# Routed expert layer: upward weights fetched for each row tile and used as the stationary operand

## The edit

w1 and w3 are no longer kept whole in SBUF. The sync engine reads each tile's expert and fetches its w1 and w3 (2 x 256 KB) into one of three buffers. They are now stationary, in pieces of 128 x 128, and the turned rows (128 columns) move, so that the product comes out with features along partitions. The four transposes of a tile and ScalarE's copy are gone, the downward product of a tile comes one step of the loop after its upward one instead of two, its output alternates between two banks, and the first rows are turned within the shared part. The sync engine's y loads and output stores are put between the weight fetches. w2 stays whole in SBUF.

```diff
-        w13 = sb("w13", [P, E, 2, F])
+        wt = sb("wt", [P, 3, 2, F])
@@ sync engine
-            for j, w in enumerate((w1_d, w3_d)):
-                sp.dma_start(w13[:, :, j, :], w.rearrange("e d f -> d e f")).then_inc(q["l_we"], 16)
+            def load_weights(b, j):
+                n = RT * b + j
+                e = sp.value_load(owner[0:1, b, j:j + 1], min_val=0, max_val=E - 1)
+                if n >= 3:
+                    sp.wait_ge(q["r_up"], n - 2)
+                for k, w in enumerate((w1_d, w3_d)):
+                    sp.dma_start(wt[:, n % 3, k, :], w[bass.ds(e, 1), :, :].rearrange("e d f -> d (e f)")).then_inc(w_in[n % 3], 16)
...
+            store_rows(0)
+            sp.wait_ge(q["m_owner"], 1)
+            for j in range(RT):
+                load_weights(0, j)
+            store_rows(1)
+            sp.wait_ge(q["m_owner"], B)
+            for j in range(3):
+                load_weights(1, j)
...
+            scattered(0)
+            for c in range(4):
+                load_y(0, c)
+            for j in range(3, RT):
+                load_weights(1, j)
+                if j >= 10 and j % 2 == 0 and j < 18:
+                    store_out(0, (j - 10) // 2)
@@ ScalarE
-                act.copy(guT[:, n % 2, :, :].rearrange("p c q -> p (c q)"), bank_of(4)).then_inc(q["r_te"], 1)
...
-                    if j >= 1:
-                        turn_out(b, j - 1)
@@ VectorE, product_rows
+                if n >= 2:
+                    dve.wait_ge(q["r_dn"], n - 1)
@@ TensorE, shared_down
+                    if g == NG - 1 and j == TG - 1:
+                        pe.wait_ge(q["m_owner"], b + 1)
+                        rows_turned(b, 0)
@@ TensorE, rows_up
+                pe.wait_ge(w_in[n % 3], 32 * (n // 3 + 1))
...
-                    last = product(bank_of(2 * k + n % 2), h_r[:, n % 4, :], w13[:, bass.ds(e, 1), k, :])
+                    for c in range(FC):
+                        last = product(bank_of(2 * k + n % 2)[:, c * P:(c + 1) * P], wt[:, n % 3, k, c * P:(c + 1) * P], h_r[:, n % 4, :])
@@ TensorE, products_turned (gone)
-                for c in range(FC):
-                    last = pe.transpose(bank_of(4)[:, c * P:(c + 1) * P], gu_r[:, n % 2, c * P:(c + 1) * P], ident[:])
@@ TensorE, rows_down
+                if j == 0:
+                    pe.wait_ge(q["s_sc"], NG * (b + 1))
...
-                    last = product(bank_of(7)[:, 0:P], guT[:, n % 2, c, :], w2[:, bass.ds(e, 1), c, :], c == 0, c == FC - 1)
+                    last = product(bank_of(down_bank[n % 2])[:, 0:P], gu_r[:, n % 2, c * P:(c + 1) * P], w2[:, bass.ds(e, 1), c, :], c == 0, c == FC - 1)
@@ TensorE, routed
-                pe.wait_ge(q["s_ac"], NG * (b + 1))
-                for j in range(2):
-                    rows_turned(b, j)
...
-                for j in range(RT + 2):
+                for j in range(RT + 1):
                     if j < RT:
+                        rows_up(b, j)
                         own[j] = expert_of(j)
-                        rows_up(b, j, own[j])
-                    if j >= 2:
-                        rows_down(b, j - 2, own.pop(j - 2))
+                    if j == 0:
+                        rows_turned(b, 1)
                     if j + 2 < RT:
                         rows_turned(b, j + 2)
-                    if 1 <= j <= RT:
-                        products_turned(b, j - 1)
+                    if j >= 1:
+                        rows_down(b, j - 1, own.pop(j - 1))
```

More of the change, by code:

```diff
@@ L222, in build @@
         s_up s_sg s_gu s_dn s_sc s_ac
-        x_st r_in0 r_in1 r_in2 r_in3 r_xt r_h r_up r_sg r_gu r_tt r_te r_dn r_y r_st0 r_st1 r_st2 r_st3
+        x_st r_in0 r_in1 r_in2 r_in3 w_in0 w_in1 w_in2 r_xt r_h r_up r_sg r_gu  r_dn r_y r_st0 r_st1 r_st2 r_st3
         y_in0 y_in1 y_in2 y_in3 y_ac out_done dve_step""".split()
         q = {n: sem(n) for n in names}
+        w_in = [q[f"w_in{s}"] for s in range(3)]
         r_in, r_st, y_in = ([q[f"{n}{s}"] for s in range(4)] for n in ("r_in", "r_st", "y_in"))
@@ L254, in col @@
             return t[:, n:n + 1] if isinstance(n, int) else t[:, bass.ds(n, 1)]
-        gate_bank, up_bank = (0, 1, 6), (2, 3, 7)
+        gate_bank, up_bank, down_bank = (0, 1, 6), (2, 3, 7), (4, 7)
         def landed(n):
@@ L301, in store_rows, with load_y, store_out, scattered @@
                                  xhat[:, TG * g:TG * (g + 1), :]).then_inc(q["x_st"], 16)
-            def load_y(b):
+            def load_weights(b, j):
[5 more added lines that the diff above has]
+                    sp.dma_start(wt[:, n % 3, k, :], w[bass.ds(e, 1), :, :].rearrange("e d f -> d (e f)")).then_inc(w_in[n % 3], 16)
+            def load_y(b, c):
+                y_v = y_d[b][0:2 * S, :].rearrange("(k t p) d -> p t k d", k=2, p=P)
+                if b > 0:
+                    sp.wait_ge(q["y_ac"], NT * (b - 1) + 2 * (c + 1))
+                for t in (2 * c, 2 * c + 1):
+                    sp.dma_start(back[:, t, :, :], y_v[:, t, :, :]).then_inc(y_in[c], 16)
+            def store_out(b, c):
+                sp.wait_ge(q["y_ac"], NT * b + 2 * (c + 1))
+                t0 = NT * b + 2 * c
+                sp.dma_start(out_v[:, t0:t0 + 2, :], x1[:, t0:t0 + 2, :]).then_inc(q["out_done"], 16)
+            def scattered(b):
                 for s in range(4):
                     sp.wait_ge(r_st[s], 16 * ((RT * (b + 1) - s + 3) // 4))
[L306 to L320, removed]
+            store_rows(0)
[6 more added lines that the diff above has]
+                load_weights(1, j)
             sp.wait_ge(q["m_inv"], B)
@@ L323, in _ @@
             sp.wait_ge(q["x_st"], 16 * NG * B)
[L324 to L327, removed]
+            scattered(0)
[5 more added lines that the diff above has]
+                    store_out(0, (j - 10) // 2)
+            scattered(1)
+            for c in range(4):
+                load_y(1, c)
+            for c in range(4):
+                store_out(1, c)
             sp.wait_ge(q["out_done"], 16 * B * 4)
@@ L643, in silu_rows @@
                 act.activation(silu[:, j % 3, :], bank_of(n % 2), ACT.Silu).then_inc(q["r_sg"], 1)
-            def turn_out(b, j):
-                n = RT * b + j
-                act.wait_ge(q["r_tt"], n + 1)
-                act.copy(guT[:, n % 2, :, :].rearrange("p c q -> p (c q)"), bank_of(4)).then_inc(q["r_te"], 1)
             def routed(b, search=None):
@@ L1124, in y_rows @@
                     dve.wait_ge(r_st[before], count)
-                dve.tensor_tensor(y_r[:, n % 4, :], bank_of(7)[:, 0:P], gb_row[:, b, :], ALU.mult).then_inc(q["r_y"], 1)
+                dve.tensor_tensor(y_r[:, n % 4, :], bank_of(down_bank[n % 2])[:, 0:P], gb_row[:, b, :], ALU.mult).then_inc(q["r_y"], 1)
             def combine(b, t):
@@ L1444, in rows_turned, with rows_up @@
                 pe.transpose(bank_of(5 + n % 2)[:, 0:P], rows_in[:, at, :], ident[:]).then_inc(q["r_xt"], 1)
-            def rows_up(b, j, e):
+            def rows_up(b, j):
                 n = RT * b + j
                 pe.wait_ge(q["r_h"], n + 1)
+                pe.wait_ge(w_in[n % 3], 32 * (n // 3 + 1))
                 if n >= 2:
@@ L1451, in rows_up, with rows_down @@
                 for k in range(2):
-                    last = product(bank_of(2 * k + n % 2), h_r[:, n % 4, :], w13[:, bass.ds(e, 1), k, :])
+                    for c in range(FC):
+                        last = product(bank_of(2 * k + n % 2)[:, c * P:(c + 1) * P], wt[:, n % 3, k, c * P:(c + 1) * P], h_r[:, n % 4, :])
                 last.then_inc(q["r_up"], 1)
-            def products_turned(b, j):
+            def rows_down(b, j, e):
                 n = RT * b + j
                 pe.wait_ge(q["r_gu"], n + 1)
-                if n >= 1:
-                    pe.wait_ge(q["r_te"], n)
+                if n >= 2:
+                    pe.wait_ge(q["r_y"], n - 1)
+                if j == 0:
+                    pe.wait_ge(q["s_sc"], NG * (b + 1))
                 for c in range(FC):
-                    last = pe.transpose(bank_of(4)[:, c * P:(c + 1) * P], gu_r[:, n % 2, c * P:(c + 1) * P], ident[:])
[L1462 to L1468, removed]
-                for c in range(FC):
-                    last = product(bank_of(7)[:, 0:P], guT[:, n % 2, c, :], w2[:, bass.ds(e, 1), c, :], c == 0, c == FC - 1)
+                    last = product(bank_of(down_bank[n % 2])[:, 0:P], gu_r[:, n % 2, c * P:(c + 1) * P], w2[:, bass.ds(e, 1), c, :], c == 0, c == FC - 1)
                 last.then_inc(q["r_dn"], 1)
@@ L1476, in expert_of @@
                     return pe.value_load(owner[0:1, b, j:j + 1], min_val=0, max_val=E - 1)
-                pe.wait_ge(q["m_owner"], b + 1)
                 if b == 0:
-                    pe.wait_ge(q["l_we"], 48)
-                pe.wait_ge(q["s_ac"], NG * (b + 1))
-                for j in range(2):
-                    rows_turned(b, j)
+                    pe.wait_ge(q["l_we"], 16)
                 own = {}
-                for j in range(RT + 2):
```

(11 more changed lines are left out.)

## What the kernel has to compute

```python
logits = flat @ gate_W.T
probs = softmax(logits)
top_v, top_i = top_k(probs, 2)
gates = zeros((T, e)).at[arange(T)[:, None], top_i].set(top_v)
g = silu(einsum('td,edf->etf', flat, w1_e))      # w1_e, w3_e: 8 x 128 x 512
u = einsum('td,edf->etf', flat, w3_e)
out_e = einsum('etf,efd->etd', g * u, w2_e)      # w2_e: 8 x 512 x 128
routed = einsum('te,etd->td', gates, out_e)
```

## Where the time went without the edit

| what | value |
|---|---|
| median of three runs | 455.0 us (453.89 to 455.12) |
| profiled execution, its own time | 453.38 us |
| its span in the trace | 451.6 us |
| TensorE busy | 375.6 us (83%) |
| VectorE busy | 290.5 us (64%) |
| ScalarE busy | 256.5 us (57%) |
| TensorE's share of the chain that ended last | 66% |
| moved by DMA | 19.61 MB |

### Profiler output for the unedited kernel

One profiled execution on the slowest core, in us unless ns is written; L12 is line 12 of the kernel. 1 busy time (PEld: TensorE's weight loads), 2 busy tenths in 40 slices (PEclk: granted clock), 3 DMA queues, 4 the chain that ended last, 5 costly groups with the idle time before them and its releaser, 6 DMA issues.

```text
span 451.6 us, 7355 instructions
## 1 busy us (share of the span) xinstructions
PE 375.6 (83%) x2270; PEld 249.0 (55%) x2270; DVE 290.5 (64%) x766; ACT 256.5 (57%) x460; POOL 116.5 (26%) x169
## 2 busy tenths in 40 slices
PE   1769899999994885985999999768688789999960
PEld 1547545555553764554566666556455547677650
DVE  1754579999999557683688888736667423452324
ACT  2035468888887284741788888456652145454520
POOL 5350111111100000004455553300000346666330
PEclk9999999999998588698999999968959899999995
DMA  6990000000000000100111111000010411212004
GB/s 159 286 335 15 2 1 0 2 1 0 2 1 1 2 0 0 49 0 23 31 42 41 42 35 25 25 12 1 1 46 1 116 25 46 61 59 53 25 23 145
DMA packets 21862, 19.61 MB, mean 43 GB/s; under 512 B 6124, under 2 KB 17124, under 8 KB 21828
## 3 DMA queue, kind: packets, MB, share of 16 engines
q1 hardware_dynamic: 16432, 11.88, 8.9%
q0 software_dynamic: 3216, 6.21, 5.7%
q10 hardware_dynamic: 2180, 1.09, 0.9%
HBM read 14.06 MB, written 5.11 MB: 42 GB/s over the span
## 4 chain that ended last, share of the span: by engine, by line
PE 66%; DVE 15%; issue 8%; ACT 5%; DMA 3%; SPq 1%; DVEq 0%; POOL 0%; ACTq 0%; POOLq 0%
PE pb L1187 54%; PE pb L1287 6%; PE pb L1461 4%; DMA x_sb<-in_L_attn_x_dram 2%; ACT el L565 2%; ACT et L570 1%; DVE el L1087 1%; DVE early L850 1%; PE pb L1444 1%; DMA y_scratch<-et,rows_to 1%; DVE x_sb L1059 1%; PE pb L1391 1%; SPq L282 1%; DVE el L949 1%; DVE early L836 1%
## 5 line engine op out<-in xcount | busy, mean ns | idle before, releaser
L412 POOL DMA_INDIRECT et<-rows_scratch,rows_from x46 | 44.7, 971 | 177.4 <-DVE rows_to L1072 136.7
L1187 PE MATMUL pb<-w,et 128*128 x184 | 88.0, 601 | 1.2 <-ACT et L635 1.2
L1117 DVE TENSOR_TENSOR el<-silu,pb 128x512 f32<-128x512 f32 x46 | 31.5, 684 | 64.4 <-ACT silu L643 64.3
L1187 PE MATMUL pb<-qk,qs 128*128 128x512 f32 x128 | 61.8, 609 | 2.3 <-ACT el L495 1.3
L1187 PEld LDWEIGHTS pb<-w,el 128*128 128x128 f32 x368 | 46.8, 191 | 29.2 <-issue 29.2
L419 POOL DMA_INDIRECT y_scratch<-et,rows_to x46 | 45.2, 982 | 47.3 <-DVE et L1125 41.5
L1187 PE MATMUL pb<-w,el 128*128 x368 | 49.9, 279 | 4.8 <-DVE et L1125 2.4
L1287 PE MATMUL pb<-ident,el 128*128 128x128 f32 x256 | 38.5, 299 | 12.2 <-DVE el L949 10.4
L528 ACT ACTIVATE early<-s_all,kguess 128x1024 bf16<-128x1024 f32 x40 | 46.1, 1152 | 2.3 <-DVE kguess L825 1.1
L1187 PEld LDWEIGHTS pb<-w,et 128*128 128x128 f32 x184 | 31.3, 190 | 25.5 <-issue 24.6
L643 ACT ACTIVATE silu<-pb 128x512 f32<-128x512 f32 x46 | 27.4, 596 | 30.6 <-PE pb L1187 29.7
(11 more groups left out here) (236 smaller groups left out, 632.6 us busy)
## 6 DMA issues: line engine op xcount, KB each, us to landing
w<-in_L_ffn_w_e_dram SPq DMA_DIRECT2D x2, 2048.0 KB, 12.7
x_sb<-y_scratch SPq DMA_DIRECT2D x16, 128.0 KB, 2.5
rows_scratch<-x_sb SPq DMA_DIRECT2D x4, 256.0 KB, 2.3
out_dram<-x SPq DMA_DIRECT2D x8, 128.0 KB, 1.9
et<-rows_scratch,rows_from POOLq DMA_INDIRECT x46, 2.7
y_scratch<-et,rows_to POOLq DMA_INDIRECT x46, 2.3
x_sb<-in_L_attn_x_dram ACTq DMA_DIRECT2D x1, 512.0 KB, 6.2
x_sb<-in_L_attn_x_dram SPq DMA_DIRECT2D x1, 512.0 KB, 7.5
```

What stands on the lines that cost most here:

```text
L412: pool.indirect_dma_start(out=rows_in[:, n % 4, :], out_offset=None, in_=rows_d[b], in_offset=bass.IndirectOffsetOnAxis(ap=rows_from[:, b, ...
L1117: dve.tensor_tensor(gu_r[:, n % 2, :], silu[:, j % 3, :], bank_of(2 + n % 2), ALU.mult).then_inc(q["r_gu"], 1)
L1187: return pe.matmul(out, lhsT, rhs, start=start, stop=stop)
```

## Measured

Faster: a run takes 3.7% less time than it did.

The changed kernel takes 438.1 us (median of four, 437.96 to 438.38) against 455.1 us before: 16.9 us less, a ratio of 0.963 (95% interval 0.961 to 0.965). The profiled execution has a span of 436.5 us, 15.1 us less than before: the execution profiled before took 453.4 us, 1.7 us less than the median, so that part of the 16.9 us lies in no trace.

A forecast was written before the change was run, and what follows sets the result against it. TensorE was taken to bound both routed parts. From 455 us, 10.5 us for the second batch and 7 us for the first were taken off, giving 437.5 us; the prediction was 438 us, range 431 to 448 us.

The forecast's parts named there:

- The main cause: Both routed parts: TensorE bounds them and loses 0.43 us of transposes a tile; a second-batch tile takes about 2.78 us.
- sixteen upward passes: Upward products of a second-batch tile: sixteen passes of 128 columns at 0.111 us take 1.78 us, 0.06 us more.
- Second batch: Routed part of the second batch: 8 us from 22 tiles, 1.5 us at its start, about 1 us at its end; 10.5 us.
- the start: Before the second batch's first upward product: most of a 2.6 us delay goes, the second tile's rows come later; 1.5 us gained.
- the drain: End of the second batch's routed part: it loses transposes and copy, about 1 us.
- a fetch at 1.6 us of the queues: Weight fetches: a tile's 512 KB need about 1.6 us, three buffers leave over 6 us, so they should stay hidden.
- First batch: Routed part of the first batch: 6 us from its tiles and 1 us at the ends, 7 us.
- the tile time of 3.0 us: First batch: a tile goes from 3.3 to 3.0 us, not 2.78, as VectorE and ScalarE wait for one another; 6 us gained.
- the ends: Ends of the first batch's routed part: 1 us gained.
- The way to a slower kernel: Weight fetches take 10 us instead of less than 6, setting 3.6 us a tile; about 470 us, chance of slower 0.09.

## Review

### Why the prediction was right, and which of its terms were not

The prediction said 438 us, faster, as TensorE bounds both routed parts and loses the transposes there. The kernel took 438.1 us. The total agrees better than the terms do, and that is luck: the terms add up to 17.5 us, the traces hold 15.1 us, and the median moved by 16.9 us.

- **The main cause held.** TensorE bounds the second batch's routed part, and it no longer transposes there. A tile of the second batch was to go from 3.15 to 2.78 us, with 0.43 us of transposes gone and 0.06 us more for sixteen upward passes at 0.111 us each. It takes 2.79 us. With only the four transposes put back, unread and without the copy, the kernel took 448.7 us instead of 438.1: 10.6 of the 16.9 us. In that trace 1.2 us of them are a last scatter of the first batch that landed in 3.4 instead of 2.2 us; about 9.5 us are TensorE's time for the transposes. With only a copy of the same size a tile put back on ScalarE, which nobody waits for, the kernel took 437.3 us: the copy's engine time was worth nothing that shows. What its place in the chain was worth no run shows.
- **Why sixteen small products cost what two large ones did.** A pass of 128 columns takes 0.111 us from start to start in the trace, a record of the old 512-column product 0.43 us: four times the columns, 3.9 times the time. The weight loads do grow, from 44.1 of 63.3 us to 48.0 of 48.0 us in the second batch's steady stretch, but beside the products. The Trainium skill, "TensorE: Matmul & The Clock Gate", section "LDWEIGHTS (loading the stationary operand)", puts a load in ns at the columns over 1.2, which gives an estimate of 128 / 1.2 = 107 ns. In the trace one load is recorded with 0.19 us, and eight in a row with 0.97 us, so they start 0.111 us apart: the spacing agrees with the estimate, the duration does not. A quarter of the old 0.43 us is 0.107 us as well, so no run here tells whether the moving columns or the loads set the 0.111 us.
- **Second batch: 10.5 us predicted, 8.9 measured.** For the start the prediction counted 1.5 us, with the later second tile already taken off. The first upward product came 2.6 us earlier and the second tile lost 0.6 us, so it was 2.0 us. From there to the last result 9 us were to come (22 tiles, and about 1 us for the drain behind the last upward product), and 7.1 + 0.6 = 7.7 us came. The missing 1.4 us are a wait that the prediction did not have. It put a fetch at 1.6 us of the queues against over 6 us of slack from three buffers. But the fourth tile's fetch stood on the sync engine behind eight y loads (the loads that bring the first batch's routed results back), went out 2.0 us after its buffer was free, and then took 6.0 us to its product with the DMA engines full. With the y loads moved two fetches back the wait moved with them, from the fourth tile to the sixth; with the weights resident it was gone, and the stretch from the first upward product to the last result was 1.7 us shorter in the trace (436.9 us in all). How the 9 us split was not as said either: from the last upward product to the last result 7.8 us became 5.2, 2.6 us less instead of 1, while the loop's first two steps took 1.3 us more than before. Another 0.8 us are lost behind the last tile: the results now come so close together at the end that three scatters queue on GpSimd, the last issued at 423.67 us for a result that was there at 422.58; before, that delay was 0.3 us.
- **First batch: the sum was right, 7 us against 6.5, and its split was wrong.** The step that failed is the tile time of 3.0 us, down from 3.3 and entered as 6 us (22 times 0.3 is 6.6), with only 1 us at the ends. From the first to the last upward product 68.3 us passed instead of 71.8: a tile takes 3.11 us on average, down from 3.27, and the steady part gave 3.5 us. VectorE also searches the second batch's thresholds there, and TensorE sets the pace of every third tile only. At 2.6 us a tile on average it is not evenly loaded: two of three tiles hold 3.27 us of its work without a gap, and the light third goes at TensorE's 2.79 us. The average busy time hid that. The other 3.0 us came from the ends, 2.6 of them because the first upward product starts earlier. With the old start put back the kernel took 441.8 us, and the first batch lost 3.3 us in the trace, of which 1.0 us is once more a slow landing of the last scatter. With VectorE's scaling of the results moved ahead of the search the kernel took 441.0 us: the order there was no obstacle.
- **The way to a slower kernel did not occur.** It was feared that owner, wait, issues and landing of a fetch take 10 us; the DMA engines went to a share of 0.68 to 0.79 and gathers and scatters landed 1.2 us later, but each has a lead of four tiles, and TensorE had no gap in the second batch's steady part. With the weights resident the tiles there took the same 2.79 us.

About 9.5 us for the transposes and 3 us for the earlier start make 12.5 of the 15.1 us that the traces hold, in runs whose intervals are about 2 us wide to either side. The rest isn't assigned to a cause: that the downward product comes one step of the loop after the upward one instead of two, that its output alternates between two banks, and that the copy is gone from the chain were not tried by themselves.

### What to carry to other kernels

Price a change of stationary and moving operand by the passes' start-to-start times in a stretch where the engine has no gap, not by their durations, which overlap. Where two engines share a loop with unequal steps, take the maximum for each step and then the mean: the maximum of the means, 2.79 us, is too low here, where a tile takes 3.11 us. Any fetch ahead of use on an in-order queue has the slack of its buffers less the longest block of issues that can stand in front of it and less its own landing under that traffic (here eight loads, over 4 us of issue, and 6 us to the product), so look for the blocks before trusting the mean.

### What the runs showed of the hardware

- Eight loads of 128 KB took 4.0 to 5.6 us of the sync engine's time to issue, and the late product moved when their place in its order moved. The traffic had its part: the delayed fetch took 6.0 us from its issue to its product at a DMA share of 1.06 (289 GB/s), against a median landing of 3.4 us for the 256 KB fetches in the run with the loads moved. The Trainium skill, "DMA: Bandwidth & Descriptors", in the section on the anatomy of one DMA, says that a wait for a semaphore happens on the issuing sequencer and not in the DMA engines. That agrees with the trace, where the sync engine itself stood in 33 waits for TensorE's upward products, 43.7 us in all, before its fetches.
- Traffic of 240 GB/s beside 46 gathers and 46 scatters lengthened their median landing from 2.7 to 3.9 and from 2.3 to 3.5 us, and changed no tile time in the steady part (2.79 us with the fetches and without; without them the landings were 2.6 and 2.3 us).
- On VectorE an operation over 128 x 1024 (MAX8) that waits for the semaphore of the one just before it (MATCH_REPLACE8, 1.21 us), whose output it reads, started 1.25 us after it, in all eight cases of the run with the scaling moved. An independent operation started 1.12 to 1.13 us after it, in all seven cases of the changed kernel. With the independent one between them the two were 1.33 us apart: 0.20 us from start to start, it cost 0.08 us there.
- The last scatter of the first batch landed 2.2 to 2.3 us after its issue in six traces, and 3.3 and 3.4 us after it in two; no edit touched it, and the second batch's attention waited for it each time.
